# A gated attention and expert kernel on one core: keys first, norms in parts, and four tiles weighted by VectorE

**Profile.** One profiled execution on the slowest core, in us unless ns is written; L12 is line 12 of the kernel. 1 busy time (PEld: TensorE's weight loads), 2 busy tenths in 40 slices (PEclk: granted clock), 3 DMA queues, 4 the chain that ended last, 5 costly groups with the idle time before them and its releaser, 6 DMA issues.

```text
span 644.3 us, 10497 instructions
## 1 busy us (share of the span) xinstructions
PE 527.8 (82%) x3644; PEld 380.1 (59%) x3644; DVE 377.5 (59%) x1071; ACT 245.3 (38%) x440; POOL 270.2 (42%) x344
## 2 busy tenths in 40 slices
PE   4068887488689999999999976075897988999997
PEld 3024544444469889889998966042564543555576
DVE  5936888578763853335775363884338396132266
ACT  0034556545323333333333433064552536422311
POOL 3499990067522067875734077897001011000000
PEclk9558999589979999999999975579898999999999
DMA  7960000011254678778886371100000000000011
GB/s 210 282 207 1 2 1 3 0 42 53 79 172 150 193 230 259 224 219 256 267 236 193 94 294 54 29 1 1 0 1 1 1 1 1 8 17 8 17 33 50
DMA packets 60811, 62.63 MB, mean 97 GB/s; under 512 B 6242, under 2 KB 52322, under 8 KB 60514
## 3 DMA queue, kind: packets, MB, share of 16 engines
q1 hardware_dynamic: 56674, 53.71, 27.8%
q0 software_dynamic: 4096, 8.40, 3.9%
HBM read 43.74 MB, written 18.35 MB: 96 GB/s over the span
## 4 chain that ended last, share of the span: by engine, by line
PE 56%; DVE 15%; POOL 15%; issue 6%; ACT 4%; DMA 2%; SPq 1%; DVEq 0%; POOLq 0%; ACTq 0%
PE bank L1041 8%; PE bank L1220 8%; PE big L1031 8%; PE big L1205 6%; PE low L1241 5%; POOL area_w L507 5%; POOL slots_in L462 5%; POOL area_w L489 3%; PE big L878 3%; PE bank L897 3%; PE bank L901 2%; PE low L854 2%; PE low L826 2%; PE bank L839 1%; PE bank L908 1%
## 5 line engine op out<-in xcount | busy, mean ns | idle before, releaser
L462 POOL DMA_INDIRECT slots_in<-area_z,pos x64 | 61.6, 963 | 84.9 <-DVE pos L1534 65.9
L1457 DVE SCALAR_TENSOR_TENSOR area_h<-area_h,big 128x1024 f32<-128x1024 f32 x46 | 56.1, 1220 | 66.5 <-ACT area_h L645 65.7
L1041 PE MATMUL bank<-area_w,area_h 128*128 128x128 f32 x736 | 89.8, 275 | 1.0 <-DVE area_h L1457 1.0
L645 ACT ACTIVATE area_h<-big 128x1024 f32<-128x1024 f32 x46 | 47.1, 1024 | 112.9 <-PE big L1031 112.9
L1031 PE MATMUL big<-area_w 128*128 128x256 f32 x368 | 89.0, 386 | 1.2 <-ACT area_w L641 1.2
L1041 PEld LDWEIGHTS bank<-area_w,area_h 128*128 128x128 f32 x736 | 85.8, 192 | 1.2 <-DVE area_h L1457 1.2
L1031 PEld LDWEIGHTS big<-area_w 128*128 128x128 f32 x368 | 67.5, 194 | 9.3 <-ACT area_w L641 1.8
L1220 PE MATMUL bank<-area_h,w_down 128*128 128x512 f32 x128 | 61.2, 614 | 0.0
L743 ACT ACTIVATE area_h<-big 128x512 f32<-128x512 f32 x64 | 38.0, 597 | 57.3 <-PE big L1205 57.1
L1417 DVE TENSOR_REDUCE neg_max<-low 128x16 bf16<-128x1024 f32 x32 | 39.0, 1220 | 15.8 <-PE low L854 15.8
L479 POOL TENSOR_SCALAR z<-x,rstd,shift 128x128 f32<-128x128 f32 x16 | 8.1, 516 | 83.9 <-DVEq L1729 45.7
(11 more groups left out here) (250 smaller groups left out, 983.3 us busy)
## 6 DMA issues: line engine op xcount, KB each, us to landing
area_w<-in_w SPq DMA_DIRECT2D x46, 512.0 KB, 3.8
slots_in<-zero_e SPq DMA_DIRECT2D x2, 2944.0 KB, 15.0
area_w<-slots_in SPq DMA_DIRECT2D x46, 128.0 KB, 3.7
slots_out<-area_w SPq DMA_DIRECT2D x46, 128.0 KB, 3.6
x<-in_x SPq DMA_DIRECT2D x8, 256.0 KB, 4.9
w_up<-in_w_up SPq DMA_DIRECT2D x1, 2048.0 KB
w_down<-in_w_down SPq DMA_DIRECT2D x1, 2048.0 KB
out<-x SPq DMA_DIRECT2D x16, 128.0 KB, 1.8
```

The costliest lines, as they stand in the source:

```text
L462: pool.indirect_dma_start(out=slots_in[g], out_offset=bass.IndirectOffsetOnAxis(ap=pos[:, k, t:t + 1], axis=0), in_=z_all[:, t, :], in_off ...
L645: act.activation(hid0[:, u, :, :], big[u][:, :].rearrange("p (f n) -> p f n", f=FC), ACT.Tanh, scale=0.5)\
L1041: ins = mm(bank[2 + u][:, t * D:(t + 1) * D], hid0[:, u, f, t * P:(t + 1) * P], wb[:, r, F + f * D:F + (f + 1) * D], start=(f == 0), stop= ...
L1457: dve.scalar_tensor_tensor(hid0[:, u, :, :], hid0[:, u, :, :], 1.0, big[u][:, :].rearrange("p (f n) -> p f n", f=FC), ALU.add, ALU.mult).t ...
```

**Starting point.**

| What | Before |
|---|---|
| Time, median of 3 runs (lowest to highest) | 644.86 us (644.82 to 646.72) |
| Profiled execution: its own time, its span | 646.13 us, 644.3 us |
| Mean granted TensorE clock over the span | 0.907 of full speed |
| TensorE busy (matmul) | 527.8 us, 82% |
| VectorE busy | 377.5 us, 59% |
| ScalarE busy | 245.3 us, 38% |
| GpSimd busy | 270.2 us, 42% |
| Chain that ended last | TensorE 56%, VectorE 15%, GpSimd 15%, issue 6% |

**Computes.**

```python
def reference(x, ctx, ...):
    # 1: 16-head attention over the context
    x = x + tanh(g_xattn[0]) * L0_xattn(layernorm(x), ctx, mask, q_w, q_b, kv_w, kv_b, proj_w, proj_b)
    # 2: 8 experts (128 -> 512 -> 128, silu), the best two of each token, softmax of their two logits
    x = x + tanh(g_ffn[0]) * L0_ffn(layernorm(x), Wg, W1, W2)
    # 3: one-head attention over the same context
    x = x + tanh(g_xattn[1]) * L1_xattn(layernorm(x), ctx, ctx, cell_mask, seq_mask, W_k, b_k, W_o, b_o)
    # 4: 8 experts (gelu), each takes the 64 tokens of a batch with the highest softmax probability
    x = x + tanh(g_ffn[1]) * L1_ffn(layernorm(x), gate_w, w1, w2)
    return x

def L0_xattn(x, context, context_mask, q_w, q_b, kv_w, kv_b, proj_w, proj_b):
    q = (x @ q_w + q_b).reshape(b, n, 16, 8)
    kv = (context @ kv_w + kv_b).reshape(b, s, 2, 16, 8)
    attn = softmax(where(context_mask, -inf, q @ kv[:, :, 0] * scale))
    return (attn @ kv[:, :, 1]).reshape(b, n, 128) @ proj_w + proj_b
```

**Patch.** In the set-up, the keys of all 16 batches are formed in one pass on VectorE ahead of the statistics of `x`, and the first norm is split: six batches first, the rest after the first batch's maxima. The value bias no longer goes into the values; it is widened by GpSimd, multiplied with the projection on TensorE and added to the output bias, and ScalarE copies the values. GpSimd adds the output bias two batches later. Behind the blocks, norm 4 of the first half is split into two pairs of chunks, and ScalarE normalizes three of the four chunks. VectorE weights and adds the first four gathered tiles of the second group (`combine_last`), GpSimd the other twelve. Norm 3 of the second half is also split into two pairs of chunks, the second of them at place 3 between the expert products. Two buffers move for this.

```diff
...
 HB = B // 2
+SHARED = CT
 AHEAD = 3
+FIRST_LOADS = 3
+FIRST_BATCHES = FIRST_LOADS * (T // X_LOADS) // TPB
 SCALE = float(DH) ** -0.5
...
         zt_c = [area_h[:, 2048 + CW * c:2048 + CW * (c + 1)] for c in range(HC)] \
-            + [area_w[:, 2048 + CW * (c % 2):2048 + CW * (c % 2 + 1)] for c in range(HC)]
+            + [area_m[:, 2048 + CW * (c % 2):2048 + CW * (c % 2 + 1)] for c in range(HC)]
         pt_c = [area_k[0:S, CW * c:CW * (c + 1)] for c in range(HC)] \
-            + [area_w[0:S, 3072 + CW * (c % 2):3072 + CW * (c % 2 + 1)] for c in range(HC)]
+            + [area_w[0:S, 6144 + CW * (c % 2):6144 + CW * (c % 2 + 1)] for c in range(HC)]
         y_last = area_w[:, 0:2 * HT * D].rearrange("p (m d) -> p m d", d=D)
...
             load(sp, "ld_q", proj_b[:, :], bcast_rows(a["proj_b"]))
-            for i in range(1, X_LOADS):
+            for i in range(1, FIRST_LOADS):
                 load_x(i)
-            load(sp, "ld_v", v_b[:, :], bcast_rows(a["kv_b"][D:2 * D]))
+            load(sp, "ld_v", v_b[:, :], a["kv_b"][D:2 * D].rearrange("(p a) -> p a", a=1))
             load(sp, "ld_r", proj_w[:, :], a["proj_w"])
+            for i in range(FIRST_LOADS, X_LOADS):
+                load_x(i)
             load(sp, "ld_mask", cell, a["cell"].rearrange("(t p) s -> p t s", p=P))
...
             pool.sem_inc(s["pool_setup"], 1)
+            loaded(pool, "ld_v")
+            pool.tensor_scalar(v_bs[:, :], zero_e[:, 0:D], v_b[:, 0:1], None, ALU.add).then_inc(s["bias_wide"], 1)
...
             def keys(c):
-                if c % BG == 0:
-                    pool.wait_ge(s["keys_in"], c // BG + 1)
+                if c == 0:
+                    pool.wait_ge(s["keys_in"], 1)
                 pool.tensor_tensor(k16[:, c, :, :], k0m[:, c, :].unsqueeze(1).broadcast_to([P, 2 * QUADS, S]),
...
             def normed(c):
-                if c == 0:
-                    pool.wait_ge(s["ln1_in"], 1)
+                if c == 0 or c == FIRST_BATCHES:
+                    pool.wait_ge(s["ln1_in"], 1 if c == 0 else 2)
                 for t in range(TPB * c, TPB * c + TPB):
...
                     pool.tensor_scalar(row, row, part[:, k, t:t + 1], None, ALU.mult).then_inc(s["p_mul"], 1)
-                pool.wait_ge(s["p_mul"], 2 * i + 2)
+                pool.wait_ge(s["p_mul"], 2 * (i - SHARED) + 2)
                 pool.tensor_tensor(y_last[:, 2 * i, :], y_last[:, 2 * i, :], y_last[:, 2 * i + 1, :], ALU.add).then_inc(s["p_sum"], 1)
-                pool.wait_ge(s["p_sum"], i + 1)
+                pool.wait_ge(s["p_sum"], i - SHARED + 1)
                 pool.tensor_tensor(x[:, t, :], x[:, t, :], y_last[:, 2 * i, :], ALU.add).then_inc(s["p_add"], 1)
...
                 normed(c)
-                biased(c)
+                if c >= 2:
+                    biased(c - 2)
                 if c + AHEAD < B:
...
                     masks()
+            biased(B - 2)
+            biased(B - 1)
...
             gather(1)
-            for i in range(GT[1]):
+            for i in range(SHARED, GT[1]):
                 weighted(i)
-            pool.wait_ge(s["ln4_in"], 2)
+            pool.wait_ge(s["ln4_in"], 3)
             for b in range(HB, B):
...
             act.activation(q_bs[:, :], q_b[:, :], ACT.Copy, scale=SCALE).then_inc(s["act_in"], 1)
+            def values(h):
+                act.wait_ge(s["pe_v"], 1 + h)
+                for k in range(2):
+                    r = slice(S * k, S * k + S)
+                    for j in range(2):
+                        v = big[h][r, 512 * j:512 * j + 512].rearrange("p (b h k d) -> p b h k d", b=4, h=PAIRS, k=2)
+                        b0 = 8 * h + 4 * j
+                        dst = vals0[r, b0:b0 + 4, :].rearrange("p b (h c) -> p b h c", h=PAIRS)[:, :, :, k * DH:(k + 1) * DH]
+                        ins = act.activation(dst, v[:, :, :, k, :], ACT.Copy)
+                ins.then_inc(s["vals_in"], 1)
+            act.wait_ge(s["pool_setup"], 2)
+            values(0)
+            values(1)
...
             def d_norm(c):
-                if c == 1:
-                    act.wait_ge(s["ln4_in"], 1)
+                act.wait_ge(s["ln4_in"], 1 if c < 2 else 2)
                 for t in range(CT * c, CT * c + CT):
...
                     c_exp(c + 2)
+            d_norm(0)
             d_norm(1)
             d_route_evac(0)
+            d_route_evac(1)
             d_norm(3)
-            for c in range(1, HC):
-                d_route_evac(c)
+            d_route_evac(2)
+            d_route_evac(3)
             d_exp(0)
...
                     if c == 0:
-                        pe.wait_ge(s["keys_in"], 2)
+                        pe.wait_ge(s["keys_in"], 1)
                 else:
...
                 pe.wait_ge(s["a_exp"], 2 * c + 2)
+                if c == 0:
+                    pe.wait_ge(s["bias_in"], 2)
                 wait(pe, s["a_read"], c)
...
                 else:
-                    pe.wait_ge(s["k_za" if c % 2 else "k_zd"], c // 2 + 1)
+                    if c == 2:
+                        pe.wait_ge(s["k_zd"], 1)
+                    else:
+                        pe.wait_ge(s["k_za"], min(c + 1, HC - 1))
                     wait(pe, s["r_zt"], ROUTED + c - 1 if c > 1 else 0)
...
-            def keys(h):
-                batches = slice(BG * h, BG * h + BG)
-                dve.wait_ge(s["pe_k"], 1 + h)
-                ch.link(dve.tensor_scalar(k0[:, batches, :], bank[h].rearrange("p (b s) -> p b s", s=S), k_b[:, 0:1], None, ALU.add))
-                ch.link(dve.tensor_tensor(k0m[:, batches, :], k0[:, batches, :], valid[:, batches, :], ALU.mult))
-                ch.link(dve.reduce_sum(key_sum[:, batches], k0m[:, batches, :], AX.X))
-                ch.link(dve.tensor_tensor(key_sum[:, batches], key_sum[:, batches], key_cnt[:, batches], ALU.mult))
-                ch.link(dve.tensor_tensor(valid[:, batches, :], masked[:, batches, :],
-                                          key_sum[:, batches].unsqueeze(2).broadcast_to([P, BG, S]), ALU.mult))
-                dve.tensor_tensor(k0m[:, batches, :], k0m[:, batches, :], valid[:, batches, :], ALU.add).then_inc(s["keys_in"], 1)
-            def values(h):
...
+            def keys():
+                dve.wait_ge(s["pe_k"], 2)
+                ch.link(dve.tensor_scalar(k0, low[:, :].rearrange("p (b s) -> p b s", s=S), k_b[:, 0:1], None, ALU.add))
+                ch.link(dve.tensor_tensor(k0m, k0, valid, ALU.mult))
+                ch.link(dve.reduce_sum(key_sum[:, :], k0m, AX.X))
+                ch.link(dve.tensor_tensor(key_sum[:, :], key_sum[:, :], key_cnt[:, :], ALU.mult))
+                ch.link(dve.tensor_tensor(valid, masked, key_sum[:, :].unsqueeze(2).broadcast_to([P, B, S]), ALU.mult))
+                dve.tensor_tensor(k0m, k0m, valid, ALU.add).then_inc(s["keys_in"], 1)
...
             loaded(dve, "ld_kv")
-            x_stats(range(0, 3))
-            keys(0)
-            keys(1)
-            x_stats(range(3, X_LOADS))
-            layer_norm(1)
+            keys()
+            x_stats(range(0, FIRST_LOADS))
+            layer_norm(1, slice(0, TPB * FIRST_BATCHES))
             dve.sem_inc(s["ln1_in"], 1)
-            loaded(dve, "ld_q")
-            dve.wait_ge(s["act_in"], 1)
-            dve.tensor_scalar(proj_b[:, :], proj_b[:, :], tg[:, 0:1], None, ALU.mult).then_inc(s["bias_in"], 1)
-            loaded(dve, "ld_v")
-            dve.wait_ge(s["pool_setup"], 2)
-            values(0)
-            values(1)
+            x_stats(range(FIRST_LOADS, X_LOADS))
+            def proj_bias():
+                dve.wait_ge(s["act_in"], 1)
+                ch.link(dve.tensor_scalar(proj_b[:, :], proj_b[:, :], tg[:, 0:1], None, ALU.mult))
+                dve.wait_ge(s["pe_b"], 1)
+                dve.scalar_tensor_tensor(proj_b[:, :], bank[3][:, 0:D], tg[:, 0:1], proj_b[:, :], ALU.mult, ALU.add)\
+                    .then_inc(s["bias_in"], 1)
...
-            for k in range(-1, TURN + 1):
+            a_step(-1)
+            layer_norm(1, slice(TPB * FIRST_BATCHES, T))
+            dve.sem_inc(s["ln1_in"], 1)
+            loaded(dve, "ld_q")
+            proj_bias()
+            for k in range(0, TURN + 1):
                 a_step(k)
...
                 for t in tiles:
-                    dve.wait_ge(s["p_add"], t - GT[0] + 1)
+                    dve.wait_ge(s["p_add"], t - GT[0] - SHARED + 1)
                     tile_stats(t, 1)
+            def combine_last(i):
+                t = GT[0] + i
+                dve.wait_ge(last_in[i], 32)
+                for k in range(2):
+                    ch.link(dve.scalar_tensor_tensor(x[:, t, :], y_last[:, 2 * i + k, :], part[:, k, t:t + 1], x[:, t, :],
+                                                     ALU.mult, ALU.add))
+                tile_stats(t, 1)
...
             c_max(3)
-            for c in range(1, HC):
-                c_add(c)
-            layer_norm(4, slice(0, HT))
+            c_add(1)
+            layer_norm(4, slice(0, 2 * CT))
```

(34 more changed lines are left out.)

**Outcome.** The kernel now needs 2.5% less time.

The changed kernel takes 628.89 us (median of 4 runs, 628.17 to 630.17) against 645.17 us before: ratio 0.9745, 95% interval 0.9721 to 0.9769. Its profiled execution took 628.42 us with a span of 626.6 us.

A forecast was written before the change was run, and what follows sets the result against it. Bounds: VectorE's first tile in the set-up, then the VectorE and TensorE chain behind the blocks with TensorE's 5.69 us stop. 6 + 4 + 8 - 2 = 16 us, from 644.9 to 629 us; 8 in 10 between 623 and 636.5.

The forecast's parts named there:

- the sum of 16 us: Forecast total gain: 6 at the set-up, 4 in the first half's routing, 8 less 2 in the second half.
- Set-up, forecast 6 us: Start of kernel: keys first and a split norm bring the first normalized tile from 30.38 to 24.5 us.
- the contention: Set-up: GpSimd spreading keys beside VectorE's norm moves the first tile from 22.5 to 24.5 us.
- First half's routing, forecast 4 us: Behind the blocks: second norm starts 1.2 us later, only two chunks follow; logits near 398, 4 us gained.
- The four weighted tiles: First half's routing: about 3.6 us of VectorE weighting, claimed to fit into the wait before the logits.
- the later stop's 5.7 us: Second half's start: TensorE's wait for the norm, claimed to go; part of the 8 us gained there.
- Second half, forecast 8 less 2 us: Second half's start: 5.7 us stop, 1.3 lower clock, 1.2 statistics gained; 2 lost before the first attention add.
- The rival with the slower end: Whole kernel: norms beside GpSimd doubled (8), VectorE piece stopping TensorE (11), no set-up gain; about 647 us; slower: 0.03.
- the 8 us piece: Second half: VectorE's statistics, norm and eight tiles ahead of the first attention add; 2 us lost, 11 in the rival.

**Why the prediction was right, and where its steps missed.**

The forecast was 629 us, between 623 and 636.5; the change took the kernel from 645.2 to 628.9 us. The main cause has two parts. The set-up hands the first normalized tile over 6.5 us earlier, and put in alone it gained 7.1 us (639.15 against 646.28 us). The rest, about 10 us, comes where the second half of the tokens starts: before, TensorE stood 5.7 us there for a norm that waits for GpSimd's weighting, and this stop is gone. With the set-up and the first half's norm in pairs kept, but the whole norm of the second half and all sixteen tiles on GpSimd put back, the kernel took 640.43 us.

In the traces the set-up gave 6.5 us (forecast 6), the stretch up to GpSimd's first gather of the second group 1.6 (none forecast), the first half's routing 2.6 (forecast 4) and everything from there on 7.0 (forecast 6). That the sum of 16 us met the 16.3 us between the medians so closely is in part luck: the 1.4 us too much for the routing were made up by 0.5 and 1.0 us too little elsewhere. The two traces differ by 17.7 us, and how much of the 1.6 us lies in the medians is open.

- **Set-up, forecast 6 us.** 30.38 to 23.89 us is 6.5. The keys took 6.5 us (forecast 6.6) and the twelve statistics 2.4 (forecast 2.6). The forecast worked the keys out from 0.69 us for 512 columns, which for five operations of 1,024 columns makes 6.9 us before the short one; one such operation took 1.22 us, less than twice 0.69. The norm beside GpSimd's spreading took 5.3 us for twelve tiles (18.44 to 23.73), where the norm for the other twenty, with GpSimd waiting, took 3.6 us: 1.7 us for the contention, set at 2. The Trainium skill, SBUF — State Buffer, section "Who interferes with whom", says that a VectorE instruction with two SBUF inputs contends with a GpSimd instruction that reads SBUF, and one with a single input outside the two-port modes does not. The trace agrees: beside GpSimd's multiplies four of five operations on two inputs took 0.44 to 0.96 us instead of 0.17, and the statistics kept their 0.20 us.
- **Between the first tile and the first gather, no term.** The profile has 1.6 us less there, and the trace before had lost 1.8 us at the first blocks of step 2 (57.6 us instead of 55.8 between two scatters), where eight matmuls took 3.78 us instead of 1.99. This is not an effect of the changed instructions that the runs could show: of seven traces with the new set-up two had the same 57.6 us and 3.78 us, and needed about 3 and 4 us more than the other five up to the gather. The granted clock from 160 to 190 us was 0.89 in these two and before, 0.94 to 1.00 in the five. What starts a lower clock in one execution and not in another was not found.
- **First half's routing, forecast 4 us, measured 2.6.** This is the mis-sized term. The forecast had the second of the two norms start 1.2 us later than the old one (measured 1.1) and "only two chunks follow it". That was wrong for TensorE: in its fixed order the logits of chunk 1 (1.7 us) came behind the transposes of chunk 2, which wait for the second norm. With the logits of chunks 0 and 1 both ahead of them, the stretch from first gather to logits fell from 29.2 to 27.8 us; the median did not show it (628.31 against 628.52 us), though that trace was shorter from the gather to the end as well (262.1 against 264.4 and 263.9 us). The four weighted tiles on VectorE did fit into the wait: they took 4.2 us (forecast 3.6) and end at 388.7 us, the logits come at 391.4.
- **The sum.** It added the routing's 4 us and the later stop's 5.7 us as if each could be had alone. Beside the new set-up, with the rest as before, the first half's norm in pairs made no gain: 640.43 us with it, 639.15 without it. In the traces there were 273.6 against 274.2 us from the first gather to the end (274.0 before), so at most 0.6 us of the routing's 2.6 were gained. An earlier routing only lengthened TensorE's stop from 5.7 to 8.5 us, since GpSimd's gathers and sixteen tiles set the start of the second half, 82 us after the first gather, in both. The sum holds because the change removes that stop as well; then both are gained.
- **Second half, forecast 8 less 2 us.** The marking of the first half's tokens got 1.1 us shorter (forecast 1.2), and the stop of 5.7 us went. The transposes and products behind it took 2.1 us less (forecast 1.3), at a granted clock of 1.00 (435 to 445 us) where it had been 0.76 (452 to 462 us). Against that TensorE waited 1.8 us for VectorE's adds (forecast 2).
- **What removes the stop.** The forecast named both the smaller number of tiles and the norm in pairs. Either is enough: with pairs and sixteen tiles on GpSimd the kernel took 630.60 us, with VectorE's four tiles and a whole norm 627.93 us, with both 628.89 and 628.52 us. With the whole norm the wait of 1.8 us is gone too, and the stretch from there to the end was 190.1 us against 191.4. That it is the faster kernel is what the trace suggests; the medians are too close to show it.

The rival with the slower end did not come. It had the norms beside GpSimd twice as long, VectorE's 8 us of statistics, norm and tiles between the expert products stopping TensorE in full, and no gain from the set-up. A norm beside GpSimd cost 1.7 us more and not twice its time, and the 8 us piece stopped TensorE for 1.8 us only. Its time of 647 us does not follow from its terms either: 6 us of set-up lost, 8 and 11 us on top of 629, less the 2 already counted, make 652 us, if the lost set-up is not part of the 8.

**What to carry to other kernels.**

Before gains at two places are added, ask what sets the start of the stage behind both: here an engine off TensorE's path, GpSimd with gathers and weighting, swallowed the first gain until its own end was no longer waited for. Of two measures against the same wait, here VectorE's four tiles and the norm in pairs, either removed it; both together gave no more than one, and the second brought a new wait of 1.8 us. When a norm is split so that half of the work can go ahead, walk the order of each consuming engine as well: work that could be done in the wait must stand ahead of it.

**What the runs showed of the hardware.**

Executions with the same instructions up to the gathers reached them at 361.9 to 366.4 us, with the granted clock lower at different places. In the two latest it was 0.63 to 0.68 from 170 to 180 us, in the changed kernel's first trace 0.66 from 170 to 175 us only, and in two other traces 1.00 throughout. The latest had 0.83 from 270 to 280 us as well, where the changed kernel's first trace had 1.00. A single profile should therefore be compared stretch by stretch, from a common mark, before a difference of 1 or 2 us is put down to an edit.
